# A cross-attention and routed FFN kernel: fold and VW on row halves, twelve x tiles normalised inside attention

## The chip, the cores and the metric

The kernel runs on one core of one Trainium2 chip. The time is device microseconds of one execution. A core has TensorE (matrix products; its weight loads are listed as an engine of their own), VectorE, ScalarE, GpSimd and SyncE, which issues transfers. In the profile's rows they are PE, PEld, DVE, ACT, POOL and SP. Every engine works through its own instructions in order and waits on semaphores for the others.

## The reference, cut to what matters

Two batches of 1024 rows of 256 numbers; 16 heads of 64; 77 context rows per batch; 8 experts. `x` is changed twice:

```python
# attention: Q from normalised x, K and V from the context
x = x + tanh(g_xattn) * xattn(layernorm(x), ctx, ctx, indicators, Wq, Wk, Wv, Wo)
# every row goes through the one expert that its scores choose
x = x + tanh(g_ffn) * ffn(layernorm(x), wr, br, w1, b1, w2, b2)

def xattn(...):
    scores = einsum("bhqd,bhkd->bhqk", Q, K) / sqrt(64)
    probs = softmax(scores) * indicators
    return (probs @ V, heads side by side) @ Wo
```

## The kernel before, in words

**What is computed in place of Q, K and V.** The kernel never forms Q. It multiplies Wq and K ahead of the queries into one matrix A (256 x 1232 for each batch, one block of 77 columns per head), so that the scores of a tile of 128 rows are one product of x and A. Likewise it multiplies V and Wo into VW (1232 x 256 for each batch), so that the attention's output is one product of probabilities and VW. These products ahead are made in float32; A, VW, x and the probabilities are then split into a high and a low float16 part (`ah`/`al`, `vwh`/`vwl`, `xth`/`xtl`, `pth`/`ptl`), and every later product is three float16 products.

**The set-up** (lines 421 to 822) is a list `fills`: each entry is one PSUM bank that TensorE fills and that ScalarE or VectorE empties, and the bank of entry n is n modulo 8. Its order is the order of the work on TensorE (lines 757 to 817): the transposed context; three banks of K; four of transposed Wq; b1; twelve banks of A, called "a" (line 798); three of V (line 778); eight of transposed x, two tiles each (line 805); five of VW for batch 0 (line 815). In "a" the two heads of a pair are multiplied together: the weights are 128 rows of transposed Wq, and the moving operand is a block-diagonal K (`kbd`, zeroed at line 1012, its blocks copied in at line 1027). V's blocks are placed the same way, scaled by the indicators and the gate, into the zeroed arrays `vb` (line 1035). For "a", "x" and "vw" ScalarE writes the high part (lines 650, 654, 659) and VectorE subtracts it for the low part (lines 1045, 1050, 1055). For all 16 tiles of x VectorE takes mean and variance (`statistics`, lines 1071 and 1074), GpSimd the power (line 563), and GpSimd and ScalarE normalise eight tiles each (lines 570 and 664), all ahead of the x transposes.

**Attention** is 16 steps, one tile each, in a pipeline over TensorE, VectorE, ScalarE and GpSimd. In step s TensorE makes the scores of tile s (line 876, three PSUM banks), the router's product of tile s−4 ahead of the last bank (line 827), transposes the probabilities of tile s−1 (line 836), and makes the weighted sum of tile s−2 (line 845), then the ranks of tile s−4 and the transposed row of tile s−3. VectorE takes maxima (line 1176) and their negatives (line 1183), finishes and normalises tile s−3, chooses the expert of tile s−4, takes the reciprocal of the sums (line 1214) and the low part of the probabilities (line 1165). ScalarE makes 16 exponentials (line 691), the high part of the probabilities (line 675) and a copy for the router (line 681). GpSimd multiplies the probabilities by the reciprocals (line 590), takes a power and scatters rows of tile s−4 to DRAM (line 580). VW of batch 1 is made in steps 0 and 1, three banks and two (lines 327, 889, 698, 1211).

**Weights of the experts.** Eight of their 16 pieces are split while attention runs: ScalarE takes the high part of a piece or of half a piece in the steps of `HIGH_AT` (line 409), VectorE the low part in those of `LOW_AT` (line 416). SyncE loads a piece once its place in the two-deep `stage` is free, and the first only when all fills are done (line 473), because `stage` holds V and the context before.

**Behind attention** come the last tiles' routing with matmuls that only keep TensorE at work (`keep_warm`), tables of the sorted rows, and 23 tiles of the experts' two products (lines 981 and 997). The change does not touch that part.

## Time and profile before

| what | value |
|---|---|
| median of three runs | 346.98 us (346.65 to 347.35) |
| the profiled execution, its own time | 347.21 us |
| its span, first to last instruction | 345.5 us |
| TensorE / weight loads busy | 319.0 us (92%) / 254.7 us (74%) |
| VectorE / ScalarE / GpSimd busy | 260.4 (75%) / 217.9 (63%) / 158.7 us (46%) |
| mean granted clock of TensorE | 0.993 of full |
| chain that ended last, by engine | TensorE 70%, ScalarE 9%, VectorE 9%, DMA 5%, GpSimd 2% |
| first scores of step 0 | 41.42 us from the span's start |

Busy shares are means over stages with different limits, so a stage is read from its own views: the chain of waits in order of time, the timeline of one engine, and the table by stage, which gives the busy time of each engine in a stretch. A matmul of float32 shows as two records with a weight load each, one of float16 as one. Starts of records are exact; busy times of neighbours overlap, so the pace of a group is its time divided by its count.

### The profile page before, as it was taken

Reading aid. Unit: us, or ns where it says so; the run is one execution under the profiler, and the core shown is the slowest. Engines: PE = TensorE matmul, PEld = TensorE weight load, DVE = VectorE, ACT = ScalarE, POOL = GpSimd, SP = SyncE. Lnnn points to the kernel's source line nnn. Section 1 sums busy time; section 2 is a strip of 40 time slices with the busy share of each in tenths; the row PEclk is TensorE's granted clock in tenths of the full one; section 3 lists DMA queues with packets and bytes.
Section 4 is the critical chain, followed back from the end, with each engine's and each line's share of the span. In section 5 each row is a group of like instructions: output and inputs, shape, how many; then the busy total and the mean of one; then the engine's idle time right before and its main releaser. Section 6 shows DMA issues by size and latency. Waiting matters only on the chain.

```text
span 345.5 us, 9316 instructions
## 1 busy us (share of the span) xinstructions
PE 319.0 (92%) x2925; PEld 254.7 (74%) x2925; DVE 260.4 (75%) x726; ACT 217.9 (63%) x850; POOL 158.7 (46%) x142
## 2 busy tenths in 40 slices
PE   3898998898999999999999769999999999999990
PEld 3797775666777778787888657777778888888860
DVE  2699853798989999999987738999984756667451
ACT  1367477999798988999960238777644444444420
POOL 8144011333545544544452512457874646455552
PEclk9999999999999999999999999999999999999997
DMA  5960160124131422324152455757334343423200
GB/s 179 361 238 1 14 232 0 46 108 139 38 148 40 146 72 114 106 80 159 42 167 77 175 137 170 221 194 209 130 108 135 139 166 119 160 105 138 83 12 0
DMA packets 26387, 42.40 MB, mean 123 GB/s; under 512 B 2985, under 2 KB 20613, under 8 KB 26213
## 3 DMA queue, kind: packets, MB, share of 16 engines
q1 hardware_dynamic: 20805, 34.69, 30.2%
q0 software_dynamic: 2016, 4.63, 3.8%
q10 hardware_dynamic: 3520, 2.49, 2.5%
q8 instruction: 26, 0.43, 0.5%
q14 instruction: 20, 0.16, 0.2%
HBM read 29.56 MB, written 6.34 MB: 104 GB/s over the span
## 4 chain that ended last, share of the span: by engine, by line
PE 70%; ACT 9%; DVE 9%; DMA 5%; issue 2%; POOL 2%; SPq 1%; ACTq 0%; DVEq 0%; POOLq 0%
PE ps L981 19%; PE ps L997 18%; PE ps L845 11%; PE ps L876 10%; ACT WALL L691 6%; PE ps L836 4%; DMA WALL<-in_x_dram 3%; PE ps L815 2%; PE ps L827 2%; PE ps L946 2%; DVE bst L1071 2%; ACT WALL L409 2%; ACT pth L675 1%; DVE WALL L1045 1%; PE ps L857 1%
## 5 line engine op out<-in xcount | busy, mean ns | idle before, releaser
L691 ACT ACTIVATE WALL<-ps,nb 128x77 f32<-128x77 f32 x256 | 79.1, 363 | 13.6 <-DVE nb L1183 13.6
L745 ACT ACTIVATE hid<-ps,b1c 128x128 f32<-128x128 f32 x184 | 52.6, 370 | 53.7 <-PE ps L981 53.5
L981 PE MATMUL ps<-fxh,WALL 128*128 128x128 f16 x528 | 81.8, 220 | 1.6 <-DVE fxl L1318 0.9
L611 POOL TENSOR_TENSOR hl<-hid,hh 128x1024 f16<-128x1024 f32 x22 | 46.8, 2125 | 55.4 <-DVE hh L1339 55.4
L997 PE MATMUL ps<-WALL,hh 128*128 x184 | 68.9, 380 | 0.0
L590 POOL TENSOR_TENSOR WALL<-WALL,rz 128x1232 f32<-128x1232 f32 x16 | 36.0, 2250 | 68.2 <-DVE rz L1214 68.2
L691 ACT ACTIVATION_READ_ACCUMULATOR WALL<-ps,nb 128x1 f32 x256 | 62.4, 245 | 0.0
L981 PEld LDWEIGHTS ps<-fxh,WALL 128*128 x528 | 49.1, 97 | 12.2 <-issue 4.5
L997 PE MATMUL ps<-WALL,hl 128*128 x184 | 49.9, 273 | 0.0
L876 PE MATMUL ps<-WALL,xth 128*128 128x462 f16 (+1 forms) x192 | 48.5, 336 | 0.4 <-ACT WALL L691 0.4
L416 DVE SCALAR_TENSOR_TENSOR WALL<-stage,WALL 128x1024 f16<-128x1024 f32 (+1 forms) x22 | 43.8, 1993 | 0.0
L845 PE MATMUL ps<-vwh,pth 128*128 128x256 f16 x160 | 43.6, 273 | 0.1
L845 PE MATMUL ps<-vwh,ptl 128*128 128x256 f16 x160 | 43.6, 273 | 0.0
L845 PE MATMUL ps<-vwl,pth 128*128 128x256 f16 x160 | 43.6, 273 | 0.0
L981 PE MATMUL ps<-fxh,w1c 128*128 128x128 f16 x208 | 40.2, 219 | 0.0
L981 PE MATMUL ps<-fxl,w1c 128*128 128x128 f16 x208 | 40.2, 219 | 0.0
L1339 DVE CAST hh<-hid 128x1024 f16<-128x1024 f32 x22 | 15.2, 689 | 27.0 <-ACT hid L745 27.0
L409 ACT ACTIVATE WALL<-stage 128x2048 f16<-128x2048 f32 (+1 forms) x20 | 32.8, 1640 | 1.6 <-DMA stage<-in_L_ffn_w_dram 1.5
L618 POOL DMA_INDIRECT out_dram<-yo,ids x23 | 30.3, 1318 | 7.6 <-issue 4.5
L876 PE MATMUL ps<-WALL,xtl 128*128 128x462 f16 (+1 forms) x96 | 32.3, 336 | 0.0
L981 PE MATMUL ps<-fxl,WALL 128*128 128x128 f16 x160 | 32.1, 219 | 0.0
L1176 DVE TENSOR_REDUCE mx<-ps 128x6 f32<-128x462 f32 (+1 forms) x48 | 27.8, 580 | 1.4 <-PE ps L876 1.4
(148 smaller groups left out, 679.2 us busy)
## 6 DMA issues: line engine op xcount, KB each, us to landing
stage<-in_L_ffn_w_dram SPq DMA_DIRECT2D x16, 1024.0 KB, 5.3
w1c<-WALL SPq DMA_DIRECT2D x13, 512.0 KB, 3.3
rr<-rowbuf SPq DMA_DIRECT2D x23, 130.0 KB, 2.1
WALL<-in_x_dram SPq DMA_DIRECT2D x4, 512.0 KB, 11.1
xr<-in_x_dram ACTq DMA_DIRECT2D x16, 128.0 KB, 2.1
WALL<-in_L_xattn_Wq_dram SPq DMA_DIRECT2D x1, 1024.0 KB, 10.2
WALL<-in_L_xattn_Wv_dram SPq DMA_DIRECT2D x1, 1024.0 KB, 10.8
WALL<-in_L_xattn_Wo_dram SPq DMA_DIRECT2D x1, 1024.0 KB, 11.7
```

The source lines that it names most:

```text
L409: nc.scalar.activation(hi, src, ACT.Copy, scale=(SC_W1, SC_W2)[p % 2]).then_inc(w_hi, 2 // parts)
L416: ins = nc.vector.scalar_tensor_tensor(lo, src, (SC_W1, SC_W2)[p % 2], hi, ALU.mult, ALU.subtract)
L590: pool.tensor_tensor(pv, pv, rz[:, par, :].unsqueeze(2).to_broadcast([P, H, KEYS]), ALU.mult).then_inc(s_nm, 1)
L611: pool.tensor_tensor(hl[:, par, :, :], hid[:, par, :, :], hh[:, par, :, :], ALU.subtract).then_inc(f_hl, 1)
L618: pool.indirect_dma_start(outf[:, :], bass.IndirectOffsetOnAxis(ids[:, t, :], 0), yo[:, t % OUTS, :], None, bounds_check=NTOK - 1, oob_is_ ...
L691: ins = act.activation(probs[:, par, h * KEYS:(h + 1) * KEYS], S[g][:, (h - h0) * KEYS:(h - h0 + 1) * KEYS], ACT.Exp, bias=nb[:, h:h + 1], ...
L745: ins = act.activation(hid[:, par, cc, :], ps[2 + 2 * par + g][:, c * P:(c + 1) * P], ACT.Gelu, bias=b1c[:, bass.ds(e * FC + cc, 1)], scal ...
L845: ins = pe.matmul(bank[:, 0:D], l[:, t % 2, c, :], r[:, t % 2, c, :], start=(c == 0 and i == 0), stop=(c == KC - 1 and i == 2))
L876: ins = pe.matmul(S[g][:, 0:nh * KEYS], l[:, k, xs], r[:, par, k, cols], start=(k == 0 and i == 0), stop=(k == DK - 1 and i == 2))
L981: ins = pe.matmul(dst, w, r[:, par, k, :], start=(k == 0 and i == 0), stop=(k == DK - 1 and i == 2))
L997: ins = pe.matmul(dst, l, part_of(e_out, at, n), start=(c == 0 and i == 0), stop=(c == FC - 1 and i == 1))
L1176: dve.tensor_reduce(mx[:, h0:h0 + nh], S[g][:, 0:nh * KEYS].rearrange("p (h k) -> p h k", k=KEYS), X_AXIS, ALU.max).then_inc(s_mx, 1)
```

## The change

What it does:

- The fold "a" works on row halves: no block-diagonal K, but for each pair two matmuls of 64 rows, one for each head, into two banks. The scores' columns are ordered by half: heads 0, 2, 4 and on, then 1, 3, 5 and on. VW is made the same way, in pairs of banks (`vw_pair`), over five chunks of 128 columns for each half and batch.
- K's banks and V's are emptied by ScalarE, every second bank of Wq by VectorE. The scaling by indicators and gate is applied once to the transposed context (`ctxV`) in place of V.
- Only four tiles of x are normalised, transposed and split in the set-up. The other twelve follow in attention, one in each of steps 1 to 12: GpSimd normalises a tile (`normal_x`, two buffers `xq`), TensorE turns it a step later behind the last bank of probabilities, ScalarE copies the high part and VectorE subtracts for the low part. VectorE takes the moments of four tiles in step 0 and of eight in step 2, GpSimd the power there.
- One VW pair is made ahead of the first scores, two in step 0, one ahead of the probabilities' transposes in step 1 and one behind them.
- GpSimd's normalisation of the probabilities is cut in two; TensorE waits for the first half before the first bank of transposes and for the second before the second.
- Nine matmuls are added at the start, two behind the context's transposes. Loads of x are split, most of them behind Wv and Wo. The experts' loads wait for two VW pairs of attention. Whole and half weight pieces fall on other steps.

The diff, cut to its core. Tables and the list of fills:

```diff
-    PK = 2 * KEYS
-    spans = [[(a, c * P - a * PK) for a in range(PAIRS) if -P < c * P - a * PK < PK] for c in range(KC)]
+    spans = [[(a, c % KCH * P - a * KEYS) for a in range(PAIRS) if -P < c % KCH * P - a * KEYS < KEYS]
+             for c in range(KC)]
+    assert KCH == 5
+    VWQ = [[(0, 0), (0, 1)], [(0, 2), (0, 3)], [(0, 4), (1, 4)], [(1, 0), (1, 1)], [(1, 2), (1, 3)]]
...
+        kT = early(0, NKT).rearrange("p (a b k) -> p a b k", a=PAIRS, b=B)
...
+        xq = wflat[:, Q0:Q0 + 4 * D].bitcast(F32).rearrange("p (r d) -> p r d", r=2)
...
+        ctxV = xr[:, :, :].rearrange("p r d -> p (r d)")[:, 0:DK * B * KEYS].rearrange("p (k m) -> p k m", k=DK)
+        warm = xt2[:, :, :].rearrange("p k m -> p (k m)").bitcast(F16)
...
-        VWF = KC // 2
-        VW_STEPS = {0: range(0, 3), 1: range(3, VWF)}
...
+        VW_SET = 1
+        VW_STEPS = {0: [(1, ps[6], ps[3]), (2, ps[4], ps[5])], 1: [(3, ps[6], ps[7])]}
+        VW_LAST = {1: [(4, ps[6], ps[7])]}
+        VW_LATE = 2 * (len(VWQ) - VW_SET)
...
+        def vw_at(q, j):
+            (b, c), (b1, c1) = VWQ[q]
+            c += j * KCH
+            if b == b1:
+                return [v[:, b, c:c + 2, :] for v in (vwh, vwl)]
+            return [v[:, 0:2, c, :] for v in (vwh, vwl)]
...
+        def head_at(h):
+            return h // PAIRS * HALF + h % PAIRS * KEYS
...
-        HIGH_AT = {1: (0, 0, 1), 2: (1, 0, 1), 3: (2, 0, 1), 5: (3, 0, 1)}
-        LOW_AT = {2: (0, 0, 1), 3: (1, 0, 1), 4: (2, 0, 2), 5: (2, 1, 2), 6: (3, 0, 2), 7: (3, 1, 2)}
+        HIGH_AT = {1: (0, 0, 2), 2: (0, 1, 2), 3: (1, 0, 1), 4: (2, 0, 2), 5: (2, 1, 2), 6: (3, 0, 1)}
+        LOW_AT = {2: (0, 0, 2), 3: (0, 1, 2), 4: (1, 0, 1), 5: (2, 0, 2), 6: (2, 1, 2), 7: (3, 0, 1)}
...
+        X0 = T // 4
+        XLAG = 1
+        XRING = 2
+        GROUPS = [(0, X0), (X0, T // 2), (T // 2, T)]
+        BY_POOL = X0 // 2
+        DEVIATED = {0: 1, 2: 2}
+        SHIFTED = {1: 1, 3: 2}
+
+        def x_turned(t):
+            u = t - XLAG
+            return u if 0 <= u < T - X0 else None
+        fills = [("ctxT", 0, "D", 0)]
+        fills += [("k", g, "A", 1 + g) for g in range(NB)]
+        fills += [("wqT", g, "AD"[g % 2], 4 + g) for g in range(4)]
+        fills += [("a", (k, g, j), "D", ((k * NB + g) * 2 + j) % 8)
+                  for k in range(DK) for g in range(NB) for j in range(2)]
+        fills += [("v", g, "A", 4 + g) for g in range(NB)]
+        fills += [("b1", 0, "A", 7), ("x", 0, "D", 0)]
+        fills += [("vw", (0, j), "D", 4 + j) for j in range(2)]
+        fills += [("x", 1, "D", 7)]
...
+        LN1_AT = of_kind["v"][NB - 1]
```

SyncE's loads, GpSimd and ScalarE:

```diff
+            def load_x(i, n0, n1):
                 for b in range(B):
-                    sp.dma_start(xa[:, i * T // 4:(i + 1) * T // 4, b, :],
-                                 xv[:, i * T // 4:(i + 1) * T // 4, b, :]).then_inc(ld_x[i], 16)
+                    sp.dma_start(xa[:, n0:n1, b, :], xv[:, n0:n1, b, :]).then_inc(ld_x[i], 16)
+            load_x(0, 0, 2)
             sp.dma_start(wv_s, wv.rearrange("(k p) n -> p k n", p=P)).then_inc(ld_wv, 16)
             sp.dma_start(wo_s, wo.rearrange("(a p) d -> p a d", p=P)).then_inc(ld_wo, 16)
+            load_x(1, 2, 4)
+            load_x(2, 4, 8)
...
-            sp.wait_ge(filled, len(fills))
+            sp.wait_ge(vw_full, 4)
...
+            def normal_x(t, to):
+                pool.wait_ge(ln1_nr, sum(t >= t0 for t0, _ in GROUPS))
+                pool.tensor_scalar(to, xall[:, t, :], rstd1[:, t:t + 1], nmr1[:, t:t + 1],
                                    ALU.mult, ALU.add).then_inc(ln1_xf, 1)
+            power(0)
+            for t in range(BY_POOL):
+                normal_x(t, xn[:, t, :])
...
-                    pv = probs[:, par, 0:HK].rearrange("p (h k) -> p h k", h=H)
-                    pool.tensor_tensor(pv, pv, rz[:, par, :].unsqueeze(2).to_broadcast([P, H, KEYS]),
-                                       ALU.mult).then_inc(s_nm, 1)
+                    for j in range(2):
+                        pv = probs[:, par, j * HALF:j * HALF + PAIRS * KEYS].rearrange("p (h k) -> p h k", h=PAIRS)
+                        pool.tensor_tensor(pv, pv, rz[:, par, j * PAIRS:(j + 1) * PAIRS].unsqueeze(2).to_broadcast(
+                            [P, PAIRS, KEYS]), ALU.mult).then_inc(s_nm, 1)
+                if s in DEVIATED:
+                    power(DEVIATED[s])
+                u = x_turned(s)
+                if u is not None:
+                    wait(pool, s_pt, NB * (u - XRING + XLAG + 1) if u >= XRING else 0)
+                    normal_x(X0 + u, xq[:, u % XRING, :])
...
+                if kind == "k":
+                    act.wait_ge(filled, n + 1)
+                    act.activation(kT[:, heads_of(arg), :, :].rearrange("p a b k -> p (a b k)"),
+                                   bank[:, 0:(heads_of(arg).stop - heads_of(arg).start) * B * KEYS],
+                                   ACT.Copy).then_inc(act_out, 1)
...
+                elif kind == "wqT" and who == "A":
...
+                    act.activation(a_place(n, ah), a_bank(n), ACT.Copy, scale=SC_A / HD ** 0.5).then_inc(hi_done, 1)
...
+                    act.wait_ge(ln1_nr, 1)
+                    for t in range(BY_POOL, X0):
...
+                    ins = act.activation(pth[:, t % 2, c0:c0 + n, :].rearrange("p c m -> p (c m)"),
+                                         PT[g][:, 0:n * P], ACT.Copy, scale=SC_P)
+                    u = x_turned(t)
+                    if g == NB - 1 and u is not None:
+                        ins = act.activation(x_place(u, xth), x_bank(), ACT.Copy)
+                    ins.then_inc(s_ph, 1)
...
+                    high_of_vw(vw_parts(s))
...
+                high_of_vw(vw_parts(s, VW_LAST))
```

TensorE:

```diff
+            def vw_pair(q, banks, done):
+                for at, (b, c) in enumerate(VWQ[q]):
+                    span = spans[c]
+                    for m, (a, o) in enumerate(span):
+                        for j in range(2):
+                            rows = slice(j * HD, (j + 1) * HD)
+                            ins = pe.matmul(banks[j][:, at * D:(at + 1) * D], vb[b][rows, a, OFF + o:OFF + o + P],
+                                            wo_s[rows, a, :], start=(m == 0), stop=(m == len(span) - 1))
+                            if at == 1 and m == len(span) - 1:
+                                ins.then_inc(done, 1)
+
+            def early_warm(count):
+                for _ in range(count):
+                    pe.matmul(ps[7][:, :], warm[:, 0:P], warm[:, :], start=True, stop=True)
+            pe.wait_ge(warmed, 1)
+            early_warm(9)
...
+                    early_warm(2)
...
+                    w, c = (wk_s, ctxT) if kind == "k" else (wv_s, ctxV)
...
-                    for i, a in enumerate(range(g * PPB, min((g + 1) * PPB, PAIRS))):
-                        ins = pe.matmul(bank[:, i * 2 * KEYS:(i + 1) * 2 * KEYS], wqT[:, a, k * P:(k + 1) * P],
-                                        kbd[:, a, b, :, :].rearrange("p j k -> p (j k)"), start=True, stop=True)
...
+                    hs = heads_of(g)
+                    if k == 0:
+                        emptied(pe, of_kind["k"][g])
+                        for m in range(hs.start // 2, (hs.stop + 1) // 2):
+                            emptied(pe, of_kind["wqT"][m])
+                    for a in range(hs.start, hs.stop):
+                        for h in range(2):
+                            rows = slice(h * HD, (h + 1) * HD)
+                            ins = pe.matmul(a_bank(n - 1 + h)[:, :, (a - hs.start) * KEYS:(a - hs.start + 1) * KEYS],
+                                            wqT[rows, a, k * P:(k + 1) * P], kT[rows, a, :, :], start=True, stop=True)
+                            if h == 0 and a == hs.stop - 1:
+                                ins.then_inc(filled, 1)
...
-                pe.wait_ge(s_nm, t + 1)
                 for g, (c0, n) in enumerate(PTB):
+                    if g < 2:
+                        pe.wait_ge(s_nm, 2 * t + g + 1)
                     wait(pe, s_pl, NB * (t - 1) + g + 1)
                     for i in range(n):
                         c = c0 + i
                         ins = pe.transpose(PT[g][:, i * P:(i + 1) * P], probs[:, t % 2, c * P:(c + 1) * P],
                                            ident[:, :])
+                    u = x_turned(t)
+                    if g == NB - 1 and u is not None:
+                        pe.wait_ge(ln1_xf, BY_POOL + u + 1)
+                        for k in range(DK):
+                            ins = pe.transpose(x_bank()[:, k, :], xq[:, u % XRING, k * P:(k + 1) * P], ident[:, :])
                     ins.then_inc(s_pt, 1)
...
+                for q, *banks in VW_STEPS.get(s, ()):
+                    if s == 1:
+                        pe.wait_ge(vw_lo, vw_number(q, 0))
+                    vw_pair(q, banks, vw_full)
                 if has(s, 1):
                     turned_probs(s - 1)
...
+                for q, *banks in VW_LAST.get(s, ()):
+                    pe.wait_ge(vw_lo, vw_number(q, 0))
+                    vw_pair(q, banks, vw_full)
                 if has(s, 2):
-                    if isinstance(s, int) and s <= B + 1:
-                        pe.wait_ge(vw_lo, VWF)
+                    if s <= B + 1:
+                        pe.wait_ge(vw_lo, VW_LATE)
```

VectorE:

```diff
+            dve.memset(warm[:, :], 1.0).then_inc(warmed, 1)
...
+                elif kind == "wqT":
+                    ins = dve.tensor_copy(wqT[:, 2 * arg:2 * arg + 2, :].rearrange("p a d -> p (a d)"), bank[:, :])
...
+            dve.wait_ge(vsc_ok, 1)
+            dve.wait_ge(dve_out, 1)
+            dve.tensor_tensor(ctxV, ctxT[:, :, :],
+                              vsc[:, :, :].rearrange("p b k -> p (b k)").unsqueeze(1).to_broadcast([P, DK, B * KEYS]),
+                              ALU.mult).then_inc(ctxv_ok, 1)
...
             for i, n in enumerate(of_kind["a"]):
-                if i == 2:
+                if i == 6:
+                    dve.wait_ge(ld_x[0], 32)
+                    moments(*GROUPS[0])
+                    variances(0)
+                if i == 8:
                     shift(0)
...
+                    u = x_turned(t)
+                    if g == NB - 1 and u is not None:
+                        ins = dve.tensor_tensor(x_place(u, xtl), x_bank(), x_place(u, xth), ALU.subtract)
+                    ins.then_inc(s_pl, 1)
...
+                if s in DEVIATED:
+                    dve.wait_ge(ld_x[DEVIATED[s]], 32)
+                    moments(*GROUPS[DEVIATED[s]])
+                    variances(DEVIATED[s])
                 dve.wait_ge(s_ex, NB * (s + 1))
                 dve.reciprocal(rz[:, par, :], z[:, par, :]).then_inc(s_rz, 1)
-                low_of_vw(vw_parts(s)[-1:])
+                def low_of_vw(parts):
+                    for q, j, bank in parts:
+                        dve.wait_ge(vw_hi, vw_number(q, j) + 1)
+                        hi, lo = vw_at(q, j)
+                        dve.tensor_tensor(lo, vw_bank(bank), hi, ALU.subtract).then_inc(vw_lo, 1)
+                low_of_vw(vw_parts(s))
+                if s in SHIFTED:
+                    shift(SHIFTED[s])
                 if has(s, 4):
                     place(s - 4)
                 if has(s, 1):
                     low_probs(s - 1)
+                low_of_vw(vw_parts(s, VW_LAST))
```

## Rows read from the trace of the kernel before

**Rows 1.** Chain of waits in order of time, set-up: start us, us, what
```profile
4.12 11.43 DMA WALL<-in_x_dram
...
33.98 7.61 PE ps L815 x34
41.59 3.13 PE ps L876 x18
```

**Rows 2.** TensorE's timeline, set-up to step 2: start us, us, instructions
```profile
6.03 3.42 PE L778 MATMUL ps<-stage,WALL 128*128 128x154 f32 x12 [0.65 <-DVE stage L1022]
9.63 2.89 PE L778 MATMUL ps<-stage,WALL 128*128 128x154 f32 x20 [0.18 <-DMA WALL<-in_L_xattn_Wk_dram]
...
15.41 8.61 PE L798 MATMUL ps<-WALL 128*128 128x154 f32 x64 [0.69 <-issue]
...
26.29 2.89 PE L778 MATMUL ps<-stage,WALL 128*128 128x154 f32 x20 [0.69 <-DVE WALL L1045]
...
41.42 0.55 PE L876 MATMUL ps<-WALL,xth 128*128 128x462 f16 x2
...
62.77 1.31 PE L836 MATMUL ps<-ident,WALL 128*128 128x128 f32 x10 [1.66 <-POOL WALL L590]
```

**Rows 3.** Table by stage: TensorE, its loads, VectorE, ScalarE, GpSimd busy, clock, DMA share, GB/s
```profile
131.91:140.07 8.16, 8.16 (x68) 6.54 (x67) 7.51 (x29) 7.48 (x39) 3.88 (x3) 1.00 0.10 33
```

**Rows 4.** Waits of all engines in five settled steps: total us, times, longest
```profile
POOL WALL L590 <- DVE rz L1214: 12.7, 5, 2.5
POOL row L575 <- DVE ve L1119: 7.9, 5, 1.6
ACT WALL L691 <- DVE nb L1183: 3.4, 5, 0.7
POOL rowbuf L580 <- issue: 0.8, 5, 0.2
```

**Rows 5.** ScalarE's timeline: first exponential of steps 0, 1, 2, 3 and 8
```profile
43.80 0.33 ACT L691 ACTIVATE WALL<-ps,nb 128x77 f32<-128x77 f32 x1 [1.58 <-DVE nb L1183]
...
52.88 0.33 ACT L691 ACTIVATE WALL<-ps,nb 128x77 f32<-128x77 f32 x1 [2.19 <-DVE nb L1183]
...
63.33 0.33 ACT L691 ACTIVATE WALL<-ps,nb 128x77 f32<-128x77 f32 x1 [0.17 <-DVE nb L1183]
...
71.35 0.33 ACT L691 ACTIVATE WALL<-ps,nb 128x77 f32<-128x77 f32 x1
...
113.54 0.33 ACT L691 ACTIVATE WALL<-ps,nb 128x77 f32<-128x77 f32 x1 [0.68 <-DVE nb L1183]
```

**Rows 6.** Weight loads of ten float32 transposes: start us, us, instructions
```profile
130.53 1.15 PEld L836 LDWEIGHTS ps<-ident,WALL 128*128 128x128 f32 x10
```

**Rows 7.** Groups by line and shape: busy us, mean ns, idle before
```profile
L416 DVE SCALAR_TENSOR_TENSOR WALL<-stage,WALL 128x1024 f16<-128x1024 f32 x12 | 14.6, 1218 | 0.0
...
L409 ACT ACTIVATE WALL<-stage 128x2048 f16<-128x2048 f32 x12 | 23.4, 1950 | 1.6 <-DMA stage<-in_L_ffn_w_dram 1.5
...
L1318 DVE TENSOR_TENSOR fxl<-ps,fxh 128x256 f16<-128x256 f32 x23 | 9.6, 418 | 4.5 <-ACT fxh L733 4.1 <-issue 0.3
...
L733 ACT ACTIVATE fxh<-ps 128x256 f16<-128x256 f32 x23 | 9.0, 392 | 11.2 <-PE ps L946 11.2
...
L1071 DVE BATCH_NORM_STATS2 bst<-WALL 128x6 f32<-128x256 f32 x16 | 5.4, 410 | 1.6 <-DMA WALL<-in_x_dram 1.6
L1050 DVE TENSOR_TENSOR xtl<-ps,xth 128x512 f16<-128x512 f32 x8 | 4.9, 682 | 0.0
...
L654 ACT ACTIVATE xth<-ps 128x512 f16<-128x512 f32 x8 | 4.0, 589 | 0.0
...
L570 POOL TENSOR_SCALAR WALL<-WALL,rstd,nmr 128x256 f32<-128x256 f32 x8 | 4.4, 557 | 0.3 <-DVE nmr L1081 0.3
```

**Rows 8.** Table by stage at the end of the trace, columns as in rows 3
```profile
337.00:339.00 2.00, 0.31 (x2) 0.00 (x0) 0.97 (x2) 0.00 (x0) 1.13 (x2) 1.00 0.02 0
340.00:341.00 1.00, 0.00 (x0) 0.00 (x0) 0.00 (x0) 0.00 (x0) 0.29 (x1) 0.69 0.02 0
```

272 lines of the change are left out of this document (115 added, 157 removed).

## The prediction, made before the changed kernel ran

> **What bounds the kernel now.** I read the chain of waits first, then the timeline of TensorE in the set-up, then a table by stage of the attention steps and the list of waits there. The chain of the set-up [rows 1] runs from the loads of x through VectorE's and GpSimd's statistics to the 34 V·Wo records (7.61 us) and reaches the first scores at 41.42 us. The reader should also see in TensorE's timeline [rows 2] that it hardly rests after 6.03: the set-up is a queue of float32 work on TensorE, and work taken out of it is gained nearly whole. From the first scores on, a settled attention step takes 8.16 us, TensorE is busy all of it and VectorE 7.51, ScalarE 7.48, GpSimd 3.88 [rows 3]. VectorE's missing 0.65 is not free: in five settled steps the waits view lists neither VectorE nor TensorE as waiting for anybody [rows 4], so the rest is its own latencies. Two engines are full at once; I take VectorE's own need as 8.1 us.
>
> The profiled execution took 347.21 us (span 345.5, 1.7 around it), 0.23 above the median of 346.98. I make the sum on 347.21 and move the result to the median.
>
> **Set-up, part by part.** K, Wq: the start is set by Wk's second part at 9.63 and by Wq's transposes, and TensorE is free for the fold at 14.7 (15.41 less 0.69 idle) [rows 2]. Eleven warming matmuls are new. They lie before 9.63: 9 at half clock cost some 3.9 us (an estimate, twice the 0.195 us that 18 score matmuls take in 3.13 [rows 1], a little wider), so the context's transposes slip from 4.6 to 5.8, and K's first group, which took 3.42 us cold against 2.89 for 20 records warm [rows 2], still ends before 9.63. Cost 0, at worst 0.7. Moving K's copies to ScalarE and half of Wq's to VectorE lets the fold begin at 15.0, not 15.41.
>
> The fold keeps 64 records of 154 columns (8.6 us now, 0.131 a record in steady pace, 8.4 in all [rows 2]), but each on 64 rows, with two halves in different banks. No row here has two halves at once. If they share no time the price is 8.4; if they overlap wholly it is 4.2. I take the pace at which float32 weight loads follow one another, 10 in 1.15 us, some 0.11 each [rows 6], because every record still brings its own load: 64 × 0.109 = 7.0, fold over at 22.0. Beside that: the Trainium skill, "TensorEngine Tiling (Array Packing)", under Tiling Modes, says that tiles of the array load weights and multiply independently of each other; by it the fold would take 4.2 and the whole kernel some 340.5 us, by the load row 7.0 and 342.8. No run of this case shows two tiles at once, so I stay with the row.
>
> V's 32 records keep their form: 32 × 0.145 = 4.6 [rows 2], to 26.6. The gating moved to a copy of the context (one VectorE operation at about 14) is hidden under the wait for Wq. Then b1 and one pair-tile of x, 5 transposes at 0.11, to 27.2, one VW pair and one more x pair-tile. A pair has 10 matmuls, 20 records of 256 columns; alone they pace at 7.61/34 = 0.224 [rows 1], shared at half of that, 0.112, which the loads just allow: 2.2 us, otherwise 4.5. With 0.5 for the last transposes the first scores start at 29.9 instead of 41.42: **11.5 us gained**. What leaves: 24 of the 32 x transposes, V's 12 scalings, the zeroing, and three of the five VW banks ahead of the scores. VectorE's side (six low folds, four tiles' moments at 0.34 [rows 7], GpSimd's power between them, six more low folds) ends near 26 and hides behind TensorE. x now loads in smaller parts, with Wv and Wo ahead of most of it; all of it is needed later than before. SP's weight loads of the experts wait for two VW pairs in step 0 rather than for the whole set-up; they have until the end of step 1.
>
> **Attention, steps 0 to 7.** Times count from the first score; the marks are the starts of the exponentials [rows 5]: now 2.4, 11.5, 21.9, 29.9 for steps 0 to 3 and 72.1 for step 8.
> - Step 0: TensorE does scores (3.1) and two pairs (4.4), VectorE the leftover low parts of VW and x, so exponentials start at 2.8. ScalarE takes the four high parts (0.5 apart, as eight took 4.0) after its exponentials, VectorE the four lows (0.61 apart, as eight took 4.9 [rows 7]) behind them and the reciprocal, until 10.7; only then come step 1's maxima. Exponentials 1 at 11.5, as now. Four tiles' moments fit into the time in which VectorE waits for ScalarE.
> - Step 1: the last pair waits for the lows of the one before, these for ScalarE's exponentials (to 16.4), so it runs from 18.3 to 20.5 with step 2's scores queued behind it on TensorE; exponentials 2 at 23.1 (now 21.9: +1.2).
> - Step 2: VectorE has eight tiles' moments (8 × 0.34 = 2.7 and their aggregation) and half a weight piece (1.2 [rows 7]) where it had a whole one; so its reciprocal is some 0.9 late, and the low parts of the probabilities and the next maxima with it. Exponentials 3 at 31.9 (+2.0).
> - Steps 3 to 7: every step adds to VectorE a 128x256 subtraction and to ScalarE a 128x256 copy (0.42 and 0.39 [rows 7], 0.34 of pace). Whole weight pieces now fall on ScalarE's steps 3 and 6 (1.95, some 0.8 over a half) and on VectorE's 4 and 7 (1.1 over a half [rows 7]). Step 3 goes by ScalarE: 7.5 [rows 3] + 0.35 + 0.8 = 8.65. Step 4 goes by VectorE: 8.1 + 0.34 + 1.1, and 0.3 because ScalarE's late copy holds up the router and so the last scores: 9.85. Step 5: 8.45. Step 6, ScalarE again: 8.6. Step 7 like step 4: 9.95. With 31.9 that is 77.4 for step 8, against 72.1: **5.3 lost**.
>
> **Steps 8 to 13.** TensorE gets two transposes more, 0.22 us (8.38), VectorE 0.34 on 8.1 (8.45), so six steps of 8.5: 6 × 0.34 = **2.0 lost**. ScalarE's 7.9 and GpSimd's 0.55 for a tile [rows 7] stay under that; TensorE's new wait for the tile stands before the last transposes, with the weighted sum queued behind it; GpSimd's new wait for a free tile buffer has the scatter of rows behind it. Both are met earlier, since a tile is made a step before it is turned. Bounds per step: 0.22 (VectorE finds the room) to 0.8 (handing over between four engines adds as much again). Steps 14, 15 and the experts' stage do not change; the halved normalisation helps only where nobody waits.
>
> Sum: −11.5 + 5.3 + 2.0 = −4.2; 347.21 − 4.2 = 343.0, at the median **342.8 us**.
>
> **The rivals.**
> - *Halves overlap wholly, weight loads too*: the fold takes 4.2, TensorE then waits for VectorE's low folds and for the moments, and the first scores start at 27.6: 2.3 less, 340.5 us. For it: the halves use different rows and banks. Against: each record has a load, and the loads pace at 0.11 [rows 6]. Chance 0.2. (It is what the Trainium skill's tiling page, named above, would have.)
> - *The clock falls in step 1.* TensorE has nothing between 14.1 and 18.3 in my timeline, 4.2 us. At the end of the trace its last matmuls fall into 337 to 339 and the granted clock is 0.69 in the slice from 340 and half after [rows 8]; a rest of 1.66 us before step 2's transposes [rows 2] left it whole. The last pair would then start at 1.2 GHz and pay what K's first group paid there: 12 records took 3.42 us, warm they take 12 × 0.145 = 1.74 [rows 2]: +1.7, 344.5 us. Chance 0.15.
> - *The x tiles cost 0.8 a step*, since both full engines now wait for one another: 12 steps × 0.45 more, 4 to 5 us, 347 us. Chance 0.1.
> - *The halves do not overlap*: two matmuls of 64 rows run one after the other. Fold 8.4 (+1.4), first pair +2.3, steps 0 and 1 with three pairs at 4.5 on the path, +5.6: 342.8 + 9.3 = **352.1 us**, slower. It decides from a record pace of about 0.16 us in the pairs on. For it: no row shows an overlap, and the float32 records are the whole set-up. Chance 0.15.
> - That the set-up does not get shorter at all would need Wv or Wo to land after 22 us; they came behind 2 MB of x before, now behind 0.5, so I give it nothing of its own.
>
> **How the numbers follow.** The forecast has 0.4, the others 0.2, 0.15, 0.1 and 0.15. The range runs from a little under the full overlap to the dear x tiles, 338.5 to 347.0, and leaves out the case without overlap and a few mishaps. Measurement of this kernel tells 0.2% (0.7 us) from no change. Faster by more: 0.4 + 0.2 + 0.14 and half of the dear tiles, 0.79; the same 0.05; slower 0.16.
>
> **What would show it.** Right: first scores near 30 us; fold records near 0.11 apart with two halves overlapping; VW pairs of 2.2 us; steps 8 to 13 at 8.5, VectorE without waits; the exponentials of step 8 some 77 us after the first score. Wrong: pairs of 4.5 us, a granted clock under 1 about 48 us, settled steps at 8.2 or at 9, or waits of TensorE for GpSimd's tile.

## The result, and the profile after

The changed kernel took 345.19 us (median of 9 runs, 344.32 to 346.10) beside 346.90 for the kernel before: a ratio of 0.995, 95% interval 0.9939 to 0.9961. It is faster by 1.7 us, where 4.2 was forecast. The profiled execution took 344.99 us with a span of 343.3, 2.2 less than the span before, and the sum below is made on that.

TensorE's timeline, set-up and steps 0 and 1 of the changed kernel (start us, us, instructions, idle before):

```profile
12.80 1.97 PE L892 MATMUL ps<-ident,WALL 128*128 128x128 f32 x16
14.88 4.95 PE L909 MATMUL ps<-WALL 64*128 64x154 f32 x64
19.75 4.47 PE L883 MATMUL ps<-xr,WALL 128*128 128x154 f32 x32
...
24.95 2.43 PE L845 MATMUL ps<-WALL,stage 64*128 64x256 f32 x20
27.31 0.66 PE L918 MATMUL ps<-ident,WALL 128*128 128x128 f32 x4
27.80 0.55 PE L993 MATMUL ps<-WALL,xth 128*128 128x462 f16 x2
...
38.84 2.43 PE L845 MATMUL ps<-WALL 64*128 64x256 f32 x20 [0.43 <-DVE vwl L1323]
41.20 1.31 PE L948 MATMUL ps<-ident,WALL 128*128 128x128 f32 x10
46.45 4.12 PE L845 MATMUL ps<-WALL 64*128 64x256 f32 x20 [3.94 <-DVE vwl L1323]
```

The fold, 8.61 us before [rows 2], takes 4.95; the first scores start at 27.80 instead of 41.42 [rows 1]. So the set-up gave 13.6 us. The last pair needs 4.12 us where the others need 2.43, after 3.94 us without work. The table by stage of these microseconds shows why (stretch, length, then busy time and count of PE, PEld, DVE, ACT, POOL, the granted clock, DMA share, GB/s):

```profile
46.00:47.00 1.00, 0.55 (x3) 0.47 (x5) 1.00 (x2) 0.81 (x3) 1.00 (x2) 0.77 0.00 0
47.00:48.00 1.00, 1.00 (x8) 0.84 (x6) 1.00 (x3) 0.00 (x0) 0.88 (x2) 0.50 0.00 0
48.00:49.00 1.00, 1.00 (x8) 0.84 (x6) 0.89 (x2) 0.00 (x0) 0.02 (x1) 0.50 0.00 0
49.00:50.00 1.00, 1.00 (x8) 0.77 (x8) 0.00 (x0) 0.00 (x0) 0.00 (x0) 0.52 0.00 0
```

The pair ran at a granted clock of 0.50, 1.2 GHz. ScalarE's timeline gives the starts of the exponentials, here of steps 0, 1, 2, 4, 5, 6, 7 and 8, which answer to [rows 5]:

```profile
30.78 0.33 ACT L775 ACTIVATE WALL<-ps,nb 128x77 f32<-128x77 f32 x1 [1.80 <-DVE nb L1289]
...
39.58 0.33 ACT L775 ACTIVATE WALL<-ps,nb 128x77 f32<-128x77 f32 x1 [1.85 <-DVE nb L1289]
...
53.39 0.33 ACT L775 ACTIVATE WALL<-ps,nb 128x77 f32<-128x77 f32 x1 [0.76 <-DVE nb L1289]
...
70.37 0.37 ACT L775 ACTIVATE WALL<-ps,nb 128x77 f32<-128x77 f32 x1
...
80.68 0.33 ACT L775 ACTIVATE WALL<-ps,nb 128x77 f32<-128x77 f32 x1 [2.52 <-DVE nb L1289]
...
90.55 0.33 ACT L775 ACTIVATE WALL<-ps,nb 128x77 f32<-128x77 f32 x1 [2.12 <-PE ps L948]
...
99.01 0.36 ACT L775 ACTIVATE WALL<-ps,nb 128x77 f32<-128x77 f32 x1
...
109.30 0.33 ACT L775 ACTIVATE WALL<-ps,nb 128x77 f32<-128x77 f32 x1 [2.50 <-DVE nb L1289]
```

Read as differences, with the trace before and the forecast's marks beside them (us; a step runs from its first exponential to the next step's). The starts of steps 3 and 9 to 14, and most of those of the kernel before, stand in the same two timelines and are not shown:

| | before | forecast | after | after less forecast |
|---|---|---|---|---|
| first scores | 41.42 | 29.9 | 27.80 | -2.1 |
| from there to exponentials 0 | 2.38 | 2.8 | 2.98 | +0.2 |
| step 0 | 9.08 | 8.7 | 8.80 | +0.1 |
| step 1 | 10.45 | 11.6 | 13.81 | +2.2 |
| steps 2 and 3 | 16.32 | 17.45 | 16.98 | -0.5 |
| step 4 | 8.71 | 9.85 | 10.31 | +0.5 |
| step 5 | 8.16 | 8.45 | 9.87 | +1.4 |
| step 6 | 8.85 | 8.6 | 8.46 | -0.1 |
| step 7 | 8.16 | 9.95 | 10.29 | +0.3 |
| steps 8 to 13 | 49.04 | 51.0 | 51.28 | +0.3 |

The last column adds up to +2.3; another 0.2 was gained behind step 13. The first scores came 2.1 earlier than forecast (in the nine other traces with the same set-up they start between 26.9 and 28.0 us, so some half a microsecond of this differs from run to run), and three places gave that back twice over: step 1, step 5, and the two steps with a whole weight piece.

Step 5 holds a wait that the forecast did not have. GpSimd's timeline there:

```profile
77.61 2.39 POOL L651 TENSOR_TENSOR WALL<-WALL,rz 128x616 f32<-128x616 f32 x2 [3.62 <-DVE rz L1318]
79.98 0.56 POOL L627 TENSOR_SCALAR WALL<-WALL,rstd,nmr 128x256 f32<-128x256 f32 x1
83.56 1.21 POOL L640 DMA_INDIRECT rowbuf<-row,pos  x1 [3.02 <-issue]
84.81 0.58 POOL L635 TENSOR_TENSOR row<-ve,nhalf 128x1 f32<-128x1 f32 x1
```

After the x tile GpSimd stands for 3.02 us, waiting for nothing that the trace names, ahead of its first scatter. In the kernel before the first scatter stood 0.18, and all later ones stand 0.17 in both:

```profile
88.15 1.21 POOL L580 DMA_INDIRECT rowbuf<-row,pos  x1 [0.18 <-issue]
```

In the changed kernel the deviation behind the scatter is late, and with it VectorE's row. The view of DMA queues for 80.5 to 83.5 (queue, kind: packets, MB, share of 16 engines) shows what moved then:

```profile
q1 hardware_dynamic: 526, 0.52, 50.5%
q14 instruction: 1, 0.01, 0.7%
```

Half of a weight piece, and one 8 KB block of instructions.

### The profile page after: what moved, and what is told of

Its sections match the earlier page's. It is cut to its first block, busy times and chain, and to the rows that moved or that the text cites. A ratio compares the mean times of both kernels' runs of the same rounds, so it can differ in the third digit from the quotient of the medians.

```text
span 343.3 us, 9440 instructions
## 1 busy us (share of the span) xinstructions
PE 317.0 (92%) x2964; PEld 247.7 (72%) x2964; DVE 254.0 (74%) x721; ACT 215.7 (63%) x859; POOL 163.3 (48%) x165
## 4 chain that ended last, share of the span: by engine, by line
PE 62%; DVE 14%; ACT 11%; DMA 5%; issue 4%; POOL 2%; SPq 1%; DVEq 0%; ACTq 0%; POOLq 0%
PE ps L1097 19%; PE ps L1113 18%; ACT WALL L775 7%; PE ps L962 7%; PE ps L993 5%; DMA WALL<-in_L_xattn_Wq_dram 3%; DVE mx L1282 2%; PE ps L948 2%; PE ps L845 2%; DVE ptl L1267 2%; PE ps L938 2%; DVE WALL L439 2%; PE ps L1062 2%; DVE vwl L1323 1%; PE ps L909 1%
## 5 line engine op out<-in xcount | busy, mean ns | idle before, releaser
L651 POOL TENSOR_TENSOR WALL<-WALL,rz 128x616 f32<-128x616 f32 x32 | 38.2, 1216 | 63.6 <-DVE rz L1318 61.0
L775 ACT ACTIVATION_READ_ACCUMULATOR WALL<-ps,nb 128x1 f32 x256 | 63.4, 248 | 0.0
L432 ACT ACTIVATE WALL<-stage 128x1024 f16<-128x1024 f32 (+1 forms) x22 | 33.6, 1526 | 0.7 <-DMA stage<-in_L_ffn_w_dram 0.7
```

The lines of the kernel that those rows point to most:

```text
L432: nc.scalar.activation(hi, src, ACT.Copy, scale=(SC_W1, SC_W2)[p % 2]).then_inc(w_hi, 2 // parts)
L651: pool.tensor_tensor(pv, pv, rz[:, par, j * PAIRS:(j + 1) * PAIRS].unsqueeze(2).to_broadcast([P, PAIRS, KEYS]), ALU.mult).then_inc(s_nm, 1)
L775: ins = act.activation(probs[:, par, head_at(h):head_at(h) + KEYS], S[g][:, (h - h0) * KEYS:(h - h0 + 1) * KEYS], ACT.Exp, bias=nb[:, h:h ...
```

## The experiments

One table for all runs. The kernel before was timed beside each group of runs, so the times are put on one scale: ratio times 346.98.

| run | ratio to before, 95% interval | us on one scale |
|---|---|---|
| changed kernel | 0.9950, 0.9939 to 0.9961 | 345.2 |
| a_warm | 0.9914, 0.9898 to 0.9931 | 344.0 |
| b_pieces | 0.9828, 0.9803 to 0.9853 | 341.0 |
| d_apart | 0.9963, 0.9950 to 0.9976 | 345.7 |
| h_samerows | 1.0158, 1.0129 to 1.0186 | 352.5 |
| i_poolshift | 0.9924, 0.9898 to 0.9950 | 344.3 |
| g_nox | 0.9801, 0.9785 to 0.9817 | 340.1 |
| f_nosub | 0.9902, 0.9877 to 0.9927 | 343.6 |
| j_three | 0.9779, 0.9754 to 0.9804 | 339.3 |
| k_both | 0.9776, 0.9749 to 0.9803 | 339.2 |
| m_late3 | 0.9753, 0.9739 to 0.9767 | 338.4 |
| l_late | 0.9731, 0.9717 to 0.9745 | 337.6 |

### Step 1: the clock (a_warm)

```diff
+        WARM1 = 27
...
+                if isinstance(s, int) and s == 1:
+                    keep_warm(WARM1, PT[NB - 1])
                 if has(s, 1):
                     turned_probs(s - 1)
```

> The changed kernel with 27 further matmuls of TensorE (128x256 bf16, result unused, 0.109 us each by the repeats of the last step's own) between pair 3 of VW and the turned probabilities of tile 0 in step 1, where TensorE idled 3.94 us. Theory (clock): the granted clock stays at 1.00 through 46:50, the last pair takes 2.43 us as the others and not 4.12, the exponentials of step 2 start 1.7 us earlier against the first scores (23.9 instead of 25.59 after them), total 343.3 us (-1.7). Rival (the chain of the last pair is set by VectorE and ScalarE): clock at 1.00, but step 2 starts less than 0.5 us earlier, total 345.0.

TensorE's timeline of step 1, then the table by stage:

```profile
38.34 2.43 PE L846 MATMUL ps<-WALL 64*128 64x256 f32 x20 [0.42 <-DVE vwl L1326]
40.71 3.12 PE L980 MATMUL ps<-ones 128*128 128x256 bf16 x27
43.66 1.26 PE L949 MATMUL ps<-ident,WALL 128*128 128x128 f32 x10
45.96 2.43 PE L846 MATMUL ps<-WALL 64*128 64x256 f32 x20 [1.04 <-DVE vwl L1326]
```

```profile
46.00:47.00 1.00, 1.00 (x10) 0.91 (x12) 1.00 (x2) 0.32 (x2) 0.88 (x2) 1.00 0.08 16
47.00:48.00 1.00, 1.00 (x12) 0.90 (x10) 1.00 (x3) 0.00 (x0) 0.53 (x1) 1.00 0.00 0
```

With the idle time filled the clock stays at 1.00, the pair takes 2.43, step 1 goes from 13.81 to 12.12 (-1.69) and the other steps stay within 0.25. The rival, that the chain sets the step whatever the clock, falls. The median came down by 1.2 on the common scale, where 1.7 was expected. The rest of step 1's excess, 0.5 over the forecast's 11.6, stands at full clock and was not taken apart here.

### Steps 4 and 7: whole weight pieces (b_pieces)

```diff
-        HIGH_AT = {1: (0, 0, 2), 2: (0, 1, 2), 3: (1, 0, 1), 4: (2, 0, 2), 5: (2, 1, 2), 6: (3, 0, 1)}
-        LOW_AT = {2: (0, 0, 2), 3: (0, 1, 2), 4: (1, 0, 1), 5: (2, 0, 2), 6: (2, 1, 2), 7: (3, 0, 1)}
-        for p in range(4, EARLY):
+        HIGH_AT, LOW_AT = {}, {}
+        for p in range(1, EARLY):
...
+                if isinstance(s, int) and s == 1:
+                    high_of_piece(0)
                 high_of_vw(vw_parts(s, VW_LAST))
...
+                if isinstance(s, int) and s == 1:
+                    low_of_piece(0)
                 low_of_vw(vw_parts(s, VW_LAST))
```

> The changed kernel with the weight pieces spread: piece 0 whole in step 1 (ScalarE and VectorE idle there ahead of the last pair), pieces 1 to 7 as halves, one half a step from ScalarE's step 1 and VectorE's step 2 on. Theory (whole pieces are on the path of steps 4 and 7, since VectorE has the x subtraction too): step 4 falls from 10.31 to about 9.1, step 7 from 10.29 to 8.5, total 342.0 us (-3.0). Rival (these steps are long by other waits, the router's and GpSimd's, and VectorE's half piece fills them): under 1 us off, 344.2 or more.

Exponentials of steps 4 and 5, in ScalarE's timeline:

```profile
70.22 0.33 ACT L774 ACTIVATE WALL<-ps,nb 128x77 f32<-128x77 f32 x1 [0.70 <-DVE nb L1290]
...
78.93 0.33 ACT L774 ACTIVATE WALL<-ps,nb 128x77 f32<-128x77 f32 x1 [0.96 <-DVE nb L1290]
```

Step 4 falls from 10.31 to 8.72, step 7 from 10.29 to 8.52: a whole piece costs these steps 1.6 and 1.8 us more than halves do. The run halves both sides at once, ScalarE's high part in steps 3 and 6 and VectorE's low part in 4 and 7, so it does not say which of them it is. The forecast had 1.1 for the low part, the difference of VectorE's busy time, and in step 4 another 0.3 for ScalarE's late copy; what the rest is was not taken apart. Step 5 also fell, from 9.87 to 8.83, and step 9 from 8.85 to 8.48, so the time came down more than expected, 4.2 us. In this trace GpSimd stands 0.81 us ahead of its first scatter instead of 3.02, and no piece is in transfer there.

### The set-up: what half-row matmuls cost (d_apart, h_samerows)

```diff
-                    for a in range(hs.start, hs.stop):
-                        for h in range(2):
+                    for h in range(2):
+                        for a in range(hs.start, hs.stop):
...
-                    span = spans[c]
-                    for m, (a, o) in enumerate(span):
-                        for j in range(2):
+                for j in range(2):
+                    for at, (b, c) in enumerate(VWQ[q]):
+                        span = spans[c]
+                        for m, (a, o) in enumerate(span):
```

> The changed kernel with the matmuls of the fold and of every VW pair in another order: all those on rows 0 to 63 of a bank, then all those on rows 64 to 127, so that neighbours in the queue use the same rows. Theory (the fold's gain is the overlap of the two halves): the fold of 64 matmuls takes 8 to 9.9 us instead of 4.95, a VW pair 4.1 to 4.9 us instead of 2.43, first scores at 32 to 34 instead of 27.80, steps 0 and 1 up to 4 us longer, total 351 to 354 us. Rival (half-row matmuls are short by themselves, order without effect): fold 4.95 +- 0.3, total 345.

TensorE's timeline: fold, first pair, last pair.

```profile
14.45 4.98 PE L909 MATMUL ps<-WALL 64*128 64x154 f32 x64
...
24.55 3.83 PE L845 MATMUL ps<-WALL,stage 64*128 64x256 f32 x20
...
46.88 3.83 PE L845 MATMUL ps<-WALL 64*128 64x256 f32 x20 [0.85 <-DVE vwl L1323]
```

By its numbers my theory failed here: the fold did not move at all, and the time rose by 0.5 us, not by 6 to 9. The rival's fold of 4.95 and total of 345 nearly came out, but not its claim that order has no effect: the pair did move, to 3.83. This order was no clean test, because in the fold only four or six records of one half come before the other half's, and the second half starts while some of the first are still to come. Step 1 even got shorter, 12.98: with longer pairs TensorE waits 0.85 instead of 3.94, and the last pair runs as fast as the first. Nor is the 0.5 us plainly the price of the order: step 7 took 11.05 in this trace, 0.76 more than in the changed kernel, and the clock fell in it, as a line of TensorE's timeline and one of the table by stage show.

```profile
99.43 0.61 PE L938 MATMUL ps<-wr_s,xt 128*128 128x8 f32 x4 [1.55 <-ACT xt L765]
```

```profile
102.00:103.00 1.00, 1.00 (x7) 1.00 (x6) 0.67 (x6) 1.00 (x9) 0.38 (x1) 0.50 0.00 0
```

So nothing could be said of the fold, and a second run took the other half away:

```diff
-                            rows = slice(h * HD, (h + 1) * HD)
+                            rows = slice(0, HD)
...
-                            rows = slice(j * HD, (j + 1) * HD)
+                            rows = slice(0, HD)
```

> The changed kernel with every matmul of the fold and of the VW pairs on rows 0 to 63, so that no two neighbours use different halves of the array; order, banks and count of the matmuls are as in the changed kernel (left out: the products of rows 64 to 127). The run with the halves ordered apart left the fold at 4.98 us, since its two banks' matmuls still ran side by side. Theory (two halves are two streams beside each other, each at the pace of a full-row record): fold 64 x 0.131 = 8.4 us, a pair 20 x 0.216 = 4.3, first scores at 27.8 + 3.4 + 1.9 = 33.1, steps 0 and 1 longer by 2 to 5.6, total 352 us (350 to 354). Rival (a half-row record is short by itself, loads pace it at 0.11): fold 7.0, pairs 2.4, first scores 30, total 347.

```profile
14.42 8.62 PE L909 MATMUL ps<-WALL 64*128 64x154 f32 x64
...
28.17 4.58 PE L845 MATMUL ps<-WALL,stage 64*128 64x256 f32 x20
```

In this timeline of TensorE the same 64 records take 8.62 us instead of 4.95, as long as full-row ones took before (8.61 [rows 2]), and the pair 4.58 instead of 2.43. First scores at 33.18, step 0 at 11.01, total 352.5. A half-row record is as long as a full-row one; the gain is all in two halves side by side, loads included. Of the 13.6 us that the set-up gave, the halves make 5.8 (3.67 in the fold, 2.15 in the pair); how the rest divides among the work moved and left out was not taken apart. The prediction's slower case was priced rightly at 352.1; the change does not meet it.

### Step 5: GpSimd's stall (i_poolshift)

```diff
+        POOL_MORE = 40
+        spare = sb("spare", [P, POOL_MORE], F32)
...
             for t in range(BY_POOL):
                 normal_x(t, xn[:, t, :])
+            for i in range(POOL_MORE):
+                pool.memset(spare[:, i:i + 1], 0.0)
```

> The changed kernel with 40 memsets of one column on GpSimd ahead of its attention steps, where it idled 12 us: nothing else. Theory (the 3.0 us that GpSimd stood before its first scatter, and not in the kernel before, is the wait for a block of its program that is fetched while a weight piece loads; more instructions ahead move the block's edge): the stall of 3.0 us at the first scatter goes or moves to another step, where it may be hidden; step 5 then 8.5 to 8.9 instead of 9.87, total 344.0 us (-1.2). Rival (the first scatter itself is slow to issue beside the piece's transfer): 2.8 to 3.2 us before the first scatter again, step 5 at 9.8, total 345.2.

GpSimd's timeline in step 5:

```profile
79.91 0.56 POOL L629 TENSOR_SCALAR WALL<-WALL,rstd,nmr 128x256 f32<-128x256 f32 x1
80.66 1.21 POOL L644 DMA_INDIRECT rowbuf<-row,pos  x1 [0.19 <-issue]
```

Forty small instructions far ahead, in idle time, and the 3.02 us are 0.19; step 5 is 8.79. No block of instructions is fetched between 79.9 and 82.9 in this trace, while a weight piece is in transfer there as before. The rival, a slow first scatter beside the transfer, falls: the scatter is the same and so is the transfer. That the wait is for GpSimd's own code fits all traces (3.0 to 3.4 us in the five whose instructions ahead of it are those of the changed kernel and whose piece is in transfer, 0.65 to 0.81 in the five with the pieces moved, 0.19 here and without the x tiles). In the ten traces with the wait, one block of queue q14 starts 2.0 to 2.2 us ahead of the first scatter (81.38 and 83.56 in the changed kernel); in the two with 0.19 that queue fetches nothing in the 13 us ahead of it (in the kernel before, 3.1 us ahead, and the wait is 0.18). Still, no row says whose block it is, so this cause is argued and not shown. The time itself tells little, 344.3 with an interval that touches the changed kernel's, because in this run the clock of step 1 was low for longer (0.50 from 44 to 50, 0.71 in the stretch to 51), and that step took 14.33, as it did in f_nosub.

### The settled step (g_nox, f_nosub)

```diff
         def x_turned(t):
-            u = t - XLAG
-            return u if 0 <= u < T - X0 else None
+            return None
...
-                    xs = bass.ds(s * P, P)
+                    xs = bass.ds(quad * P, P)
```

> The changed kernel without the twelve x tiles in attention (no normalising, turning, copy or subtraction of them; the scores of tile s use the x tile s modulo 4): shows what the x tiles cost where they were put. Theory (0.34 us in a settled step, whole pieces, clock and GpSimd's stall apart from it): settled steps 8.16, total down by 12 x 0.34 = 4.1 to 340.9 us. Rival (the x tile makes the other losses too, 0.8 us a step): 335 to 336 us. Second rival (the longer step is GpSimd's two-part normalising of probabilities, or the turned halves): settled steps stay at 8.4 or more, total over 343.5.

The second leaves out only the subtraction:

```diff
-                    u = x_turned(t)
-                    if g == NB - 1 and u is not None:
-                        ins = dve.tensor_tensor(x_place(u, xtl), x_bank(), x_place(u, xth), ALU.subtract)
...
-                                ins = pe.matmul(S[g][:, 0:nh * KEYS], l[:, k, xs], r[:, par, k, cols],
+                                ins = pe.matmul(S[g][:, 0:nh * KEYS], l[:, k, xs if i < 2 else bass.ds(quad * P, P)],
+                                                r[:, par, k, cols],
```

> The changed kernel without VectorE's subtraction that makes the low part of the twelve x tiles (left out: those low parts; the scores of tile s take the low part of tile s modulo 4); GpSimd's normalising, TensorE's two turns and ScalarE's copy stay. Theory (VectorE sets the settled step of 8.49: 8.1 of its own before, and 0.34 for the subtraction): settled steps fall to 8.38, the pace of TensorE with two transposes more, total down by 12 x 0.11 plus 0.3 in the steps with whole pieces, 343.5 us against 345.2. Rival (the hand-over between four engines makes the 0.34): settled steps stay at 8.45 or more, total 344.8. Second rival (TensorE's turns cost nothing): 8.16, total 341.

One row of the table by stage each, for steps 8 to 13: the changed kernel,

```profile
109.30:160.58 51.28, 50.38 (x402) 39.15 (x401) 46.86 (x175) 46.52 (x229) 27.28 (x30) 1.00 0.29 94
```

without the subtraction,

```profile
108.82:159.06 50.24, 49.90 (x404) 39.69 (x403) 45.23 (x169) 46.50 (x228) 27.35 (x31) 1.00 0.31 99
```

and without the x tiles:

```profile
105.31:154.29 48.98, 48.59 (x391) 38.24 (x389) 44.75 (x169) 45.01 (x222) 24.16 (x25) 1.00 0.32 102
```

Divided by six: 8.55, 8.37 and 8.16 us a step, where it was 8.17 before. Without the subtraction the step is 8.37 in the mean (8.01 to 8.67), the 8.38 of TensorE with two transposes more, and TensorE is busy 49.90 of 50.24 us; so VectorE sets the rest. Without the tiles it is back at the old step. The x tiles therefore cost 0.33 to 0.39 a step, as forecast (0.34), and GpSimd's halved normalising nothing. Without them the whole attention is 5.6 shorter: some 4.1 for twelve tiles, 1.4 in step 5, where the stall is gone too.

### Versions without the three losses (j_three, k_both, m_late3, l_late)

j_three joins a_warm and b_pieces and moves eight tiles' moments to step 1, where VectorE waited 3.76 us for the exponentials:

```diff
-        DEVIATED = {0: 1, 2: 2}
-        SHIFTED = {1: 1, 3: 2}
+        DEVIATED = {0: 1, 1: 2}
+        SHIFTED = {1: 1, 2: 2}
```

> The changed kernel with the warming matmuls of step 1, the weight pieces spread as in the run before, and the moments of the last eight tiles in step 1 (where VectorE waited 3.76 us for the exponentials) instead of step 2. Theory (three separate losses, which add): against the changed kernel -1.7 for the clock, -4.5 for the pieces, and 2.7 + 0.6 of moments leave VectorE's step 2, which is worth 0.3 to 0.9 since ScalarE then sets that step: total 345.2 - 6.8 = 338.4 us. Rival (the last pair's low parts come late because piece 0's low part now stands ahead of them): step 1 back at 13 us or more, total 340 or more.

VectorE's timeline, end of step 1:

```profile
48.01 2.28 DVE L439 SCALAR_TENSOR_TENSOR WALL<-stage,WALL 128x2048 f16<-128x2048 f32 x1
50.21 1.28 DVE L1327 TENSOR_TENSOR vwl<-ps,vwh 128x512 f16<-128x512 f32 x2
51.41 0.62 DVE L1286 TENSOR_REDUCE mx<-ps 128x6 f32<-128x462 f32 x1
```

339.3, and step 1 at 13.58: for step 1 the rival was right, if not for its total of 340 or more. While the last pair ran at half speed, piece 0's low part was hidden behind it; with the pair fast, it is what the next maxima wait for.

k_both instead puts the two late pairs next to each other, with banks 4 and 5 for the last one, and it also takes both parts of piece 0 ahead of the probabilities' parts in step 1:

```diff
-        VW_STEPS = {0: [(1, ps[6], ps[3]), (2, ps[4], ps[5])], 1: [(3, ps[6], ps[7])]}
-        VW_LAST = {1: [(4, ps[6], ps[7])]}
+        VW_STEPS = {0: [(1, ps[6], ps[3]), (2, ps[4], ps[5])], 1: [(3, ps[6], ps[7]), (4, ps[4], ps[5])]}
+        VW_LAST = {}
...
+                    if isinstance(t, int) and t == 0 and g == 1:
+                        pe.wait_ge(vw_lo, VW_LATE)
...
+                    if isinstance(s, int) and s == 1:
+                        high_of_piece(0)
                     high_probs(s - 1)
...
+                    if isinstance(s, int) and s == 1:
+                        low_of_piece(0)
                     low_probs(s - 1)
```

> As the run with three edits, but both late VW pairs stand next to each other in step 1, the fourth in banks 4 and 5, so TensorE waits for VectorE once and not twice; the turned probabilities of tile 0 wait for their low parts instead, and the warming matmuls go between. Theory (the wait for the pair ahead is what makes step 1 long): step 1 at 11.4 instead of about 12.1, total 337.8 us. Rival (ScalarE's and VectorE's work in step 1, two highs, a piece, three probability parts behind the exponentials, is what sets it): step 1 at 12 or more, total 338.4 or more.

Step 1 at 13.49, total 339.2: the new order is worth 0.1 as long as the piece's low part stands there. So the last two runs move that part into step 2, m_late3 on j_three, with the pairs apart, l_late on k_both, with both together (the cut is l_late's):

```diff
-                    if isinstance(s, int) and s == 1:
-                        low_of_piece(0)
...
+                if isinstance(s, int) and s == 2:
+                    low_of_piece(0)
                 if isinstance(s, int) and s in LOW_AT:
```

> The run with both pairs next to each other, with one edit: piece 0's low part (2.29 us of VectorE) moves from step 1 to step 2, where VectorE waited some 3 us for the exponentials. Theory (in step 1 the low part stands ahead of the probabilities' low parts and so of the next maxima, all of it on the path): step 1 falls from 13.49 by 2.2 to 11.3, step 2 stays at 8.46 or grows to at most 9.0, total 337.2 us. Rival (ScalarE's whole high part is what is late): step 1 at 12.9 or more, total 338.8.

> The run with three edits, with the same move of piece 0's low part to step 2; the two late pairs stay apart, as in the changed kernel. Theory: step 1 falls from 13.58 by 1.5 to the 12.1 that the warmed kernel has, total 337.7 us; putting the pairs next to each other is then worth 0.8. Rival (the pairs' places do not matter): step 1 at 11.3, as in the run with both pairs.

VectorE's timeline of l_late, steps 1 and 2:

```profile
47.98 1.62 DVE L1273 SCALAR_TENSOR_TENSOR ptl<-ps,pth 128x512 f16<-128x512 f32 x3 [1.19 <-ACT pth L755]
49.52 0.63 DVE L1288 TENSOR_REDUCE mx<-ps 128x6 f32<-128x462 f32 x1
...
51.59 3.42 DVE L439 SCALAR_TENSOR_TENSOR WALL<-stage,WALL 128x2048 f16<-128x2048 f32 x2
55.51 0.25 DVE L1326 RECIPROCAL rz<-z 128x16 f32<-128x16 f32 x1 [0.50 <-ACT WALL L775]
```

A piece and a half, 3.42 us, now fit ahead of a reciprocal that waits for ScalarE all the same; step 2 stays at 8.45. Step 1 is 12.12 in m_late3, as expected (total 338.4 for 337.7), and 11.77 in l_late, where 11.3 was expected: VectorE waits 1.19 us for ScalarE's probabilities, which stand behind the whole high part. The two differ in the place of the pairs and in that of ScalarE's high part, so 0.35 is the price of both together. l_late, 337.6 us, beats the kernel before by 2.7% and the change by 2.2%.

## Why the prediction was right and wrong

The changed kernel gained 2.2 us between the two profiled executions, and the sum had 4.2. Four of its steps failed: three of them put a loss in attention at nothing or too low, and one put the gain of the set-up too low.

- **Set-up, mis-sized.** The step that failed is "because every record still brings its own load: 64 × 0.109 = 7.0". The pace of single loads [rows 6] is no floor for two halves: their loads run side by side as well. Measured 4.95: each half runs at 0.130 a record, which makes 4.2 for its 32, and TensorE's loads wait 0.5 in the fold for VectorE's low parts. Both are as the rival had them, and the first scores at 27.80 are its 27.6. The Trainium skill, "TensorEngine Tiling (Array Packing)", Tiling Modes, Key Properties, says that different tiles can load weights and multiply in parallel. The fold's 8.62 on one half against 4.95 on two agrees with it. V (4.47 for 4.6) and the pair (2.43 for 2.2) were right in kind and near in size.
- **Step 1, a rival at 0.15 that came true.** The timeline had TensorE's rest within 0.6 us of its place (14.7 to 18.7 after the first scores; forecast 14.1 to 18.3), and the price of 1.7 was met: a_warm gave back 1.69. In that there is luck: the price is that of 12 records of another shape, and a pair has 20, which at half the pace throughout would lose 2.2 to 2.4; it lost less because the clock was back at full before its end. The sum's step that failed is "exponentials 2 at 23.1 (now 21.9: +1.2)", with nothing in it for the clock: step 1 took 13.81 where 11.6 was forecast. I let the rest of 1.66 us that left the clock whole [rows 2] stand against the rows at the end of the trace [rows 8], though the rest in my timeline was 4.2. The sign named for being wrong, a clock under 1 about 48 us, is there: 0.50. That the time of 345.2 lies near this rival's 344.5 is luck, since that sum kept the set-up too long and lacked the next two losses.
- **Steps 4 and 7, mis-sized.** Right that the whole pieces tell there; the terms of 1.4 (1.1 and the router's 0.3) and of 1.5 over a step of 8.45 came out at 1.6 and 1.8 over halves, and the two steps together 0.8 longer than forecast.
- **Step 5, missing.** "Step 5: 8.45" has no term for GpSimd standing 3.0 us, and no rival has one; it is worth 1.1 (step 5 in i_poolshift against the changed kernel). Why GpSimd stands there is open, as said above. The other 0.3 stands in all runs with x tiles and a shorter wait (8.8) and was not taken apart.
- **Steps 2, 3 and 6** went 0.6 better than forecast. Steps 3 and 6, which the forecast had go by ScalarE's whole high part (8.65 and 8.6), took 8.45 and 8.46, no more than a settled step. Why step 2 took 8.53 and not 8.8 was not taken apart.
- **Settled steps, right**: 8.5 forecast, 8.49 in five of the six, with VectorE as the bound and TensorE 0.1 under it, as the two runs without parts of the tile show. The sixth, step 9, took 8.85; with the pieces spread it is 8.48. The rival of 0.8 a step falls. (Its price was also added up wrongly: 12 × 0.45 is 5.4, not 4 to 5.)

So the direction held, but two errors of opposite sign stood in the sum, and that they half cancel is luck: 2.1 too little gained ahead of the first scores, 4.1 too little lost from there to the end of step 7.

## What to carry to other kernels

Where work moves from a set-up into steps of a pipeline, give each engine's queue of the first steps its own timeline and look for two things: a TensorE rest ahead of matmuls on the path (here 3.94 us, 1.7 lost at 1.2 GHz), which matmuls without use filled at no cost (in a_warm the last pair started 18.65 us after the first scores, as in the changed kernel), and uneven side work, which belongs in steps whose other work has not begun yet. Here that rearranging is worth 7.6 us, more than four times what the change itself gave. A loss that hides behind another (the piece behind the slow pair) shows only when the first is gone, so such edits are tried together as well as one by one.

## What the hardware showed

- Two 64-row float32 halves ran side by side, weight loads too: 64 records took 4.95 us, and 8.62 with all of them on one half. In d_apart the second half of the first pair starts at 25.96, when seven of ten records of the first half have started, and the first half's last one, with its semaphore, only at 26.60: a later matmul on other rows started ahead of earlier ones, so here TensorE did not keep its instructions in order between the halves. The Trainium skill, "TensorE: Matmul & The Clock Gate", Part 2, Step-by-step, says that matmuls stay in program order and that only weight loads are pulled ahead. This trace differs, and the measurement decides.
- The granted clock fell to 0.50 after 3.94 us of rest; after 0.85 and 1.04 us it stayed at 1.00. Between them a rest alone does not tell: in step 7 of d_apart the clock fell after 1.55 us, in step 7 of the changed kernel it stayed whole after 1.53, and after 1.66 in the kernel before.
- GpSimd stood for 3.02 us at an instruction for which the trace names no wait. With forty instructions more ahead of it the wait was 0.19.
